# Four fused graph layers on eight cores: the folded product in two steps, six more dummy matmuls, new step lists

## The diff under test

`set_att` becomes one step for each half of the contraction, so other steps can stand between them; `high_att` waits for both. `keep_busy` gets three more groups (4, 5, 6) of two matmuls, which go to another PSUM bank. All six step lists are new. Cut to the head of each list:

```diff
     "PE":
-        ("keep_busy", 0), ("keep_busy", 1), ("set_att", 0), ("gram", 0), ("set_vec", 0), ("keep_busy", 2),
-        ("keep_busy", 3), ("gram_turn", 0), ("gram", 1), ("att_v", 0), ("gram_turn", 1), ("set_down", 0), ("gram", 2),
-        ("att_v", 1), ("set_wo", 0), ("att_t", 0), ("att_t", 1), ("gram", 3), ("att_scores", 0), ("gram_turn", 2),
+        ("keep_busy", 0), ("keep_busy", 1), ("keep_busy", 4), ("keep_busy", 2), ("gram", 0), ("keep_busy", 3),
+        ("keep_busy", 5), ("set_att", 0), ("set_att", 1), ("gram_turn", 0), ("set_vec", 0), ("keep_busy", 6),
+        ("gram", 1), ("gram", 2), ("set_down", 0), ("gram_turn", 1), ("att_v", 0), ("att_v", 1), ("gram_turn", 2),
+        ("att_t", 0), ("att_t", 1), ("set_wo", 0), ("att_scores", 0), ("att_scores", 1), ("gram", 3), ("att_v", 2),
...
-        ("mha_turn11", 2), ("mha_wo", 1), ("last_add0", 3), ("mha_ctx", 2), ("mha_turn00", 3), ("mha_turn01", 3),
-        ("last_add1", 3), ("mha_wo_high", 2), ("mha_wo", 2), ("mha_turn10", 3), ("mha_turn11", 3), ("last_ctx0", 3),
+        ("mha_wo", 1), ("mha_ctx", 2), ("last_add1", 3), ("last_add0", 3), ("mha_turn00", 3), ("mha_wo_high", 2),
+        ("mha_turn01", 3), ("mha_wo", 2), ("mha_turn10", 3), ("mha_turn11", 3), ("last_ctx0", 3), ("last_ctx1", 3),
     "DVE":
-        ("set_key_bias", 0), ("set_rep", 0), ("set_bias", 0), ("set_reps", 0), ("incidence", 0), ("incidence", 1),
-        ("degrees", 0), ("set_column", 0), ("rest_att", 0), ("gram_scale", 0), ("set_vec", 0), ("rest_Wv0T", 0),
-        ("degrees", 1), ("gram_scale", 1), ("incidence", 2), ("incidence", 3), ("set_down", 0), ("set_wo", 0),
+        ("set_rep", 0), ("set_reps", 0), ("incidence", 0), ("set_bias", 0), ("incidence", 1), ("degrees", 0),
+        ("gram_scale", 0), ("incidence", 2), ("set_column", 0), ("rest_att", 0), ("set_vec", 0), ("rest_Wv0T", 0),
+        ("degrees", 1), ("gram_scale", 1), ("degrees", 2), ("gram_scale", 2), ("set_down", 0), ("incidence", 3),
     "ACT":
-        ("high_att", 0), ("x_high", 0), ("high_Wv0T", 0), ("x_high", 1), ("gram_turn", 0), ("adj_high", 0),
+        ("high_att", 0), ("adj_high", 0), ("high_Wv0T", 0), ("x_high", 0), ("gram_turn", 0), ("adj_high", 1),
     "POOL":
-        ("x_rest", 0), ("x_rest", 1), ("x_rest", 2), ("x_rest", 3), ("v0_rest", 0), ("v0_rest", 1),
+        ("adj_rest", 0), ("x_rest", 0), ("x_rest", 1), ("x_rest", 2), ("v0_rest", 0), ("x_rest", 3),
     "SP":
-        ("load_bv3", 0), ("load_folded", 0), ("load_adjT", 0), ("load_folded", 1), ("load_adjT", 1),
-        ("load_Wv0T", 0), ("load_xT", 0), ("load_xT", 1), ("load_WdownT", 0), ("load_adjT", 2), ("load_adjT", 3),
-        ("load_xT", 2), ("load_WoT", 0), ("load_xT", 3), ("load_rows", 0), ("load_W2", 0), ("load_x", 0),
+        ("load_bv3", 0), ("load_adjT", 0), ("load_adjT", 1), ("load_folded", 0), ("load_folded", 1),
+        ("load_adjT", 2), ("load_Wv0T", 0), ("load_WdownT", 0), ("load_xT", 0), ("load_xT", 1), ("load_xT", 2),
+        ("load_xT", 3), ("load_WoT", 0), ("load_adjT", 3), ("load_x", 0), ("load_rows", 0), ("load_x", 1),
...
             def keep_busy(s):
                 pe.wait_ge(fill_ready, 1)
-                for _ in range(6 if s == 0 else 3):
-                    mm(bank(0, 0), fill[:, 0:P], fill[:])
+                for _ in range((6, 3, 3, 3, 2, 2, 2)[s]):
+                    mm(bank(NS - 1, 0) if s > 3 else bank(0, 0), fill[:, 0:P], fill[:])
 
-            def set_att(s):
+            def set_att(o):
                 pe.wait_ge(column_ready, 1)
-                for o in range(C):
-                    pe.wait_ge(folded_in[o], 16)
-                    for m in range(C):
-                        last = mm(bank(NS - 2, m)[:, 0:D + 2], wk0[:, o, chunk(m)], wq0[:, o, :], o, C)
+                pe.wait_ge(folded_in[o], 16)
+                for m in range(C):
+                    last = mm(bank(NS - 2, m)[:, 0:D + 2], wk0[:, o, chunk(m)], wq0[:, o, :], o, C)
                 last.then_inc(att_mm, 1)
...
                     if name == "att":
-                        act.wait_ge(att_mm, 1)
+                        act.wait_ge(att_mm, C)
```

More of the change, by code:

```diff
@@ L73 @@
 ORDER = {
-    "PE": [("keep_busy", 0), ("keep_busy", 1), ("set_att", 0), ("gram", 0), ("set_vec", 0), ("keep_busy", 2),
-        ("keep_busy", 3), ("gram_turn", 0), ("gram", 1), ("att_v", 0), ("gram_turn", 1), ("set_down", 0), ("gram", 2),
-        ("att_v", 1), ("set_wo", 0), ("att_t", 0), ("att_t", 1), ("gram", 3), ("att_scores", 0), ("gram_turn", 2),
-        ("att_scores", 1), ("gram_turn", 3), ("att_v", 2), ("att_v", 3), ("att_out_high", 0), ("att_out_high", 1),
-        ("att_out", 0), ("att_out", 1), ("att_t", 2), ("att_t", 3), ("att_scores", 2), ("att_scores", 3),
-        ("gcn_ax", 0), ("gcn_ax", 1), ("gcn_1_high", 0), ("att_out_high", 2), ("gcn_1", 0), ("att_out", 2),
[6 rows of a table removed]
[L86 to L94, removed]
[9 rows of a table removed]
@@ L104 @@
-    "DVE": [("set_key_bias", 0), ("set_rep", 0), ("set_bias", 0), ("set_reps", 0), ("incidence", 0), ("incidence", 1),
-        ("degrees", 0), ("set_column", 0), ("rest_att", 0), ("gram_scale", 0), ("set_vec", 0), ("rest_Wv0T", 0),
-        ("degrees", 1), ("gram_scale", 1), ("incidence", 2), ("incidence", 3), ("set_down", 0), ("set_wo", 0),
-        ("degrees", 2), ("gram_scale", 2), ("degrees", 3), ("gram_scale", 3), ("att_exp", 0), ("att_exp", 1),
[11 rows of a table removed]
-        ("hyper_down", 1), ("hyper_down", 2), ("hyper_y", 1), ("rest_WoT", 0), ("hyper_x", 3), ("hyper_y", 2),
[18 rows of a table removed]
@@ L138 @@
-    "ACT": [("high_att", 0), ("x_high", 0), ("high_Wv0T", 0), ("x_high", 1), ("gram_turn", 0), ("adj_high", 0),
-        ("gram_turn", 1), ("att_v", 0), ("v0_high", 0), ("x_high", 2), ("att_v", 1), ("v0_high", 1), ("x_high", 3),
-        ("att_t", 0), ("att_t", 1), ("att_exp", 0), ("gram_turn", 2), ("att_exp", 1), ("gram_turn", 3),
-        ("adj_high", 1), ("high_W1", 0), ("e0_high", 0), ("e0_high", 1), ("adj_high", 2), ("att_v", 2), ("att_v", 3),
-        ("v0_high", 2), ("high_W2", 0), ("high_W3", 0), ("att_t", 2), ("att_t", 3), ("att_exp", 2), ("att_exp", 3),
[8 rows of a table removed]
-        ("squares0", 2), ("squares1", 2), ("mha_xt", 0), ("gm_high", 3), ("mha_q", 0), ("y2_high", 1), ("hyper_x", 3),
[6 rows of a table removed]
+    "PE": [("keep_busy", 0), ("keep_busy", 1), ("keep_busy", 4), ("keep_busy", 2), ("gram", 0), ("keep_busy", 3),
+        ("keep_busy", 5), ("set_att", 0), ("set_att", 1), ("gram_turn", 0), ("set_vec", 0), ("keep_busy", 6),
+        ("gram", 1), ("gram", 2), ("set_down", 0), ("gram_turn", 1), ("att_v", 0), ("att_v", 1), ("gram_turn", 2),
+        ("att_t", 0), ("att_t", 1), ("set_wo", 0), ("att_scores", 0), ("att_scores", 1), ("gram", 3), ("att_v", 2),
+        ("att_out_high", 0), ("att_out", 0), ("gram_turn", 3), ("att_out_high", 1), ("att_out", 1), ("att_v", 3),
+        ("att_t", 2), ("att_t", 3), ("att_scores", 2), ("gcn_ax", 0), ("gcn_ax", 1), ("att_scores", 3),
[7 rows of a table added]
+        ("hyper_up_high", 1), ("gcn_2a", 3), ("hyper_down_high", 0), ("hyper_down", 0), ("hyper_square", 0),
+        ("gcn_3s_high", 3), ("gcn_3s", 3), ("hyper_up01", 1), ("hyper_x", 2), ("gcn_3a_high", 3), ("gcn_3a", 3),
+        ("hyper_up23", 1), ("hyper_out_high", 0), ("hyper_out", 0), ("hyper_up_high", 2), ("hyper_up01", 2),
+        ("hyper_up23", 2), ("hyper_x", 3), ("hyper_down_high", 1), ("hyper_down", 1), ("mha_xt", 0),
+        ("hyper_down_high", 2), ("hyper_square", 1), ("hyper_down", 2), ("hyper_square", 2), ("mha_qk_high", 0),
+        ("hyper_up_high", 3), ("hyper_up01", 3), ("mha_qk01", 0), ("mha_qk23", 0), ("hyper_out_high", 1),
+        ("hyper_out", 1), ("mha_v", 0), ("hyper_out_high", 2), ("hyper_up23", 3), ("mha_scores0", 0),
+        ("hyper_out", 2), ("mha_xt", 1), ("hyper_down_high", 3), ("mha_scores1", 0), ("mha_qk_high", 1),
+        ("mha_qk01", 1), ("mha_qk23", 1), ("hyper_down", 3), ("hyper_square", 3), ("mha_v", 1), ("mha_xt", 2),
[9 rows of a table added]
@@ new lines @@
+    "DVE": [("set_rep", 0), ("set_reps", 0), ("incidence", 0), ("set_bias", 0), ("incidence", 1), ("degrees", 0),
+        ("gram_scale", 0), ("incidence", 2), ("set_column", 0), ("rest_att", 0), ("set_vec", 0), ("rest_Wv0T", 0),
+        ("degrees", 1), ("gram_scale", 1), ("degrees", 2), ("gram_scale", 2), ("set_down", 0), ("incidence", 3),
+        ("set_wo", 0), ("att_exp", 0), ("degrees", 3), ("att_exp", 1), ("gram_scale", 3), ("att_out", 0),
+        ("x0_means", 0), ("x0_stats", 0), ("att_out", 1), ("x0_means", 1), ("x0_stats", 1), ("x0_norm", 0),
+        ("x0_norm", 1), ("att_exp", 2), ("rest_W1", 0), ("gcn_ax", 0), ("gcn_ax", 1), ("rest_W2", 0), ("att_exp", 3),
[8 rows of a table added]
+        ("x2_norm", 0), ("hyper_x", 3), ("square_sum", 1), ("square_sum", 2), ("hyper_down", 1), ("rest_Wv3T", 0),
+        ("hyper_down", 2), ("mha_xt", 0), ("hyper_y", 1), ("hyper_y", 2), ("hyper_out", 1), ("x2_means", 1),
[18 rows of a table added]
```

(17 more changed lines are left out.)

## What the kernel has to compute

```python
# x (64, 128, 256), adj (64, 128, 128), float32
def attention(x):             # L0
    weight = adj * exp((x @ Wq.T + bq) @ (x @ Wk.T + bk).T)
    return weight / weight.sum(2) @ (x @ Wv.T + bv)
def gcn(x):                   # L1
    x = relu(adj @ (x @ W1) + b1)
    x = relu(adj @ (x @ W2) + b2)
    return adj @ (x @ W3) + b3
def hyper(x):                 # L2, H = (adj != 0), w = first row of adj
    conv = lambda x, W, b: Dinv * (H @ (Binv * (H.T @ (x @ W.T)))) + b
    return conv(layer_norm(relu(conv(x, Wup, bup))) * gamma + beta, Wdown, bdown) + x
def mha(x):                   # L3, 8 heads of 32
    scores = (q @ k.T) * 32 ** -0.5 * (2 * adj)
    return (softmax(scores) @ v) @ Wo.T + bo
for layer in (attention, gcn, hyper, mha):
    x = layernorm(x + layer(x))
```

## Where the time went without the edit

| | |
|---|---|
| time, median of 2 runs | 151.23 us (151.07 to 151.39) |
| the profiled execution: its time, its span | 150.08 us, 148.3 us |
| spans of the 8 cores | 147.6 to 148.3 us |
| TensorE busy | 139.4 us (94%) |
| VectorE busy | 128.2 us (86%) |
| ScalarE busy | 112.1 us (76%) |
| GpSimd busy | 89.0 us (60%) |
| inputs read, outputs written | 7.36 MB, 1.05 MB |

### Profiler output for the unedited kernel

The page is one execution under the profiler, slowest core; times in us unless marked ns, Lnnn a source line. Parts: engine busy times, 40 slices in busy tenths (PEclk is TensorE's granted clock), DMA queues, the critical chain, the costliest instruction groups (busy, mean ns, idle before and its releaser), DMA issues.

```text
span 148.3 us, 3293 instructions; the slowest of 8 cores (147.6 to 148.3 us)
## 1 busy us (share of the span) xinstructions
PE 139.4 (94%) x1183; PEld 129.0 (87%) x1183; DVE 128.2 (86%) x341; ACT 112.1 (76%) x329; POOL 89.0 (60%) x97
## 2 busy tenths in 40 slices
PE   5899999999999999999999999899999999989970
PEld 4498989999999999999999999689889789757850
DVE  5899999398997796599888889798989999999994
ACT  3053685978759978795989259799999999999530
POOL 2016367794996015884998159994589379352541
PEclk9999999999999999999999999999999999999999
DMA  2999899100000100110001000000000000200123
GB/s 28 261 279 326 229 299 361 67 0 7 0 0 4 27 9 0 38 42 0 0 0 40 0 0 0 4 2 0 0 4 0 0 4 0 73 2 4 35 71 106
DMA packets 5184, 8.61 MB, mean 58 GB/s; under 512 B 688, under 2 KB 2992, under 8 KB 5168
## 3 DMA queue, kind: packets, MB, share of 16 engines
q1 hardware_dynamic: 5168, 8.41, 19.1%
HBM read 7.36 MB, written 1.05 MB: 57 GB/s over the span
## 4 chain that ended last, share of the span: by engine, by line
PE 68%; DVE 19%; DMA 3%; POOL 2%; issue 2%; ACT 2%; SPq 1%; DVEq 0%
PE ps L421 59%; DMA folded<-in_weights 3%; PE ps L735 3%; DVE pr L1181 2%; PE ps L766 2%; DVE mx L1187 2%; PE ps L676 1%; DVE x L1129 1%; DVE split L1044 1%; DVE st L1120 1%; POOL f_rest L1286 1%; DVE x L1172 1%; DVE rows L1050 1%; DVE var L1124 1%; PE ps L761 1%
## 5 line engine op out<-in xcount | busy, mean ns | idle before, releaser
L948 ACT ACTIVATE pr<-pr,mx 128x128 f32<-128x128 f32 x64 | 25.0, 405 | 0.2 <-DVE mx L1187 0.2
L1290 POOL TENSOR_TENSOR x<-x,rows 128x512 f32<-128x512 f32 x16 | 20.6, 1288 | 3.8 <-PE ps L421 3.8
L1335 POOL TENSOR_TENSOR pr<-pr,den 128x512 f32<-128x512 f32 x14 | 14.4, 1041 | 11.0 <-DVE den L1192 11.0
L1135 DVE TENSOR_TENSOR z_rest<-ps,z_high 128x512 fp32r<-128x512 f32 x16 | 10.8, 687 | 4.2 <-ACT ps L901 2.0
L1280 POOL TENSOR_TENSOR xT_rest<-xT,xT_high 128x512 fp32r<-128x512 f32 x4 | 5.6, 1399 | 14.1 <-ACT xT_high L844 14.1
L1129 DVE TENSOR_SCALAR x<-x,st,rstd 128x256 f32<-128x256 f32 x24 | 11.8, 535 | 2.3 <-POOL rstd L1322 2.1
L1322 POOL TENSOR_TENSOR rstd<-var,neg_half 128x2 f32<-128x2 f32 x12 | 9.3, 772 | 7.2 <-DVE var L1124 6.6
L948 ACT ACTIVATION_READ_ACCUMULATOR pr<-pr,mx 128x1 f32 x64 | 13.0, 203 | 0.0
L1317 POOL TENSOR_TENSOR up_rest<-upT,up_high 128x512 fp32r<-128x512 f32 x8 | 10.5, 1319 | 2.7 <-ACT upT L915 2.6
L1181 DVE SCALAR_TENSOR_TENSOR pr<-ps,adjB 128x512 f32<-128x512 f32 x16 | 10.5, 680 | 0.3 <-PE ps L421 0.2
L1187 DVE TENSOR_REDUCE mx<-pr 128x4 f32<-128x512 f32 x16 | 10.5, 675 | 0.1
(11 more groups left out here) (215 smaller groups left out, 536.6 us busy)
## 6 DMA issues: line engine op xcount, KB each, us to landing
split<-in_weights SPq DMA_DIRECT2D x4, 512.0 KB, 12.7
xT<-in_xT SPq DMA_DIRECT2D x4, 256.0 KB, 7.2
x<-in_x SPq DMA_DIRECT2D x4, 256.0 KB, 13.2
out_x<-x SPq DMA_DIRECT2D x8, 128.0 KB, 1.8
split<-in_weights SPq DMA_DIRECT2D x1, 516.0 KB, 7.9
folded<-in_weights SPq DMA_DIRECT2D x2, 256.0 KB, 4.8
adjT<-in_adjT SPq DMA_DIRECT2D x4, 128.0 KB, 6.4
split<-in_weights SPq DMA_DIRECT2D x2, 256.0 KB, 10.0
```

The lines of the kernel that those rows point to most:

```text
L948: act.activation(pr[s][:, b, k, :], pr[s][:, b, k, :], ACT.Exp, bias=mx[s][:, b, k:k + 1], accum_out=den[s][:, b, 0, k:k + 1]).then_inc(ex ...
L1135: dve.tensor_tensor(part_rest[s][:], halves(s, k), part[s][:], ALU.subtract).then_inc(done, 1)
L1290: pool.tensor_tensor(t[s][:], t[s][:], row.unsqueeze(1).broadcast_to([P, GB, D]), ALU.add).then_inc(done, 1)
L1335: pool.tensor_tensor(pr[s][:, b, heads], pr[s][:, b, heads], den[s][:, b, 1, heads].unsqueeze(2).broadcast_to([P, HB, P]), ALU.mult).then_ ...
```

## Forecast, written ahead of the run

The prediction took TensorE as the bound, idle 8.9 of 148.3 us. Set-up +0.55, later waits -0.9 and tail -0.4 gave about -0.75 us, from 151.23 to 150.5 us, range 148.4 to 152.3.

## Measured

The edit cost 1.3% of the run time.

| | before | after |
|---|---|---|
| time, median | 150.48 us (10 runs) | 152.63 us (11 runs) |
| ratio, 95% interval | | 1.013 [1.010, 1.016] |
| TensorE busy | 139.4 us | 142.5 us |
| VectorE busy | 128.2 us | 129.8 us |
| ScalarE busy | 112.1 us | 111.3 us |

The kernel became about 2.0 us slower (0.013 x 150.48); further runs of the kernel before brought its own median from 151.23 to 150.48 us.

The account below looks back on a forecast made before the run.

Parts of the forecast that it names:

- The matmuls stay the same: Whole kernel: matmuls unchanged, so new step lists win only idle time, at most 2.5 us ahead of the tail.
- The set-up: At the start: six added dummies cost 1.65 us, may cover 0.7 + 0.4 us of waits; +0.55 us, no transposed-input stall.
- The later waits: TensorE's later waits for a normalised tile and GpSimd's softmax products: two thirds of 1.4 us won, -0.9 us.
- The tail: End of the kernel, 4.6 us of idle TensorE: last products and norms change places only locally, -0.4 us.
- The way to the other side: From 100 us on: a poorly placed step stalls three nearly full engines, 3 us or more, to about 154.5 us.

## Review

### Why the prediction missed: the new order made pauses of its own

The forecast was 150.5 us from 151.23, a gain of 0.75 us; the kernel went from 150.48 to 152.63 us, 1.013 [1.010, 1.016], a loss of 2.0.

**The main cause** is the new order of the steps from about 29 us on, in the lists of all engines together. It brings TensorE to nine steps a little before their inputs are ready, and each time the engine stops for 0.1 to 0.4 us. Measured between points before which both kernels have done the same steps, TensorE needs 18.29 in place of 17.34 us for the stretch from 29 to 46 us, 39.22 in place of 38.55 for that to 85 us, and 58.51 in place of 58.36 for the rest: 1.8 us in sum. The pauses at the nine steps, less those of the kernel before, add up to the first two of these losses (0.95 and 0.67 us).

That the order does it, and not a late set-up, was shown by joining parts of both kernels. The stretch from 46 to 85 us took 38.5 us whenever the old order ran there and 39.2 whenever the new one did, in all nine further runs, six of which joined old and new lists, at about 22, 29 or 46 us. With the set-up of before ahead of the new order, the pauses stood at the same nine steps, each within 0.02 us in the median. With the new set-up ahead of the old order, which then started 2.7 us late, none of them was there, and the stretch from 29 to 46 us took 17.59 us. With the old order put back from 46 us on alone, the kernel took 1.006 [1.003, 1.009] times the time before, about half of the loss taken back. Two open ends: the kernels joined at 29 us lost 1 to 3 us at the joint itself, so their times don't divide the loss, and which engine's list makes a pause was not tested.

**"The matmuls stay the same, so new lists can win only idle time, at most 2.5 us."** This is the step that failed. It took the idle time as a stock that can only be drawn from. A list also makes idle time, and here it made more than it removed. The waits that the step counted did shrink, from 4.2 to 2.6 us (the five that it named make 4.0; a sixth of 0.2 us, for VectorE's `pr`, stands in the same list); but the weight loads fell from 29.30 to 28.31 us in the window from 18.5 to 48 us, and from 41.97 to 41.50 us in that from 48 to 90 us.

**The set-up: +1.65 us for six dummies less 1.1 us of waits covered, +0.55 us; no stall for the transposed input.** Right in sign and about in size. The start of the work at 29 us came 0.70 us later in the one profiled execution than in the other; but that of the kernel before was 0.4 us under its median (150.08 against 150.48 us), and of the 2.0 us lost the order's 1.8 leave about 0.2 us for the set-up (an estimate). No wait for the transposed input appeared. Leaving the six dummies out moved that start back by 0.55 us on the median core, but this couldn't be had: the slowest core waited for its operands instead, or ran at a lower mean clock (0.982 to 0.984, against 0.991 or more with the dummies), and the kernel took 1.017 [1.014, 1.020] times the time before.

**The later waits: two thirds of 1.4 us won, -0.9 us.** The two waits named (0.7 us for a normalised tile, 0.7 for GpSimd's softmax products) went, both from the part behind 85 us. In their place came one of 0.7 us for ScalarE's `v` and short pauses, and that part still lost 0.15 us; from 29 us on the balance is 1.8 us lost, so the term had the wrong sign.

**The tail: -0.4 us.** It stayed: from the start of TensorE's last step to the end both kernels take 4.9 us.

**The way to the other side: a badly placed step in the stage from 100 us on, +3 us.** The side was right, and badly placed steps were the kind of cause; place and size were wrong. A stall did come in that stage (0.7 us for ScalarE's `v`; TensorE was busy 19.25 in place of 19.94 of 20 us from 100 us on), but from 85 us on only 0.15 us was lost in all, and 1.6 us between 29 and 85 us.

One contributor could be seen and taken away, without a gain. GpSimd's new list puts a subtraction of 128x516 right behind the operation that releases VectorE's norms; the subtraction starts 0.06 us ahead of the norms, and these take 1.69 in place of 0.73 us. With it held until the norms were done, the norms took 0.73 us, but the kernel took 1.006 [1.004, 1.009] times the time before, against 1.009 [1.006, 1.012] for the change as it is on another chip with a like clock. On both chips TensorE was granted 0.81 of its clock from about 22 us on, and on the second the change as it is has the pause behind these norms on one core of eight only. So what the collision costs at the full clock wasn't measured, and what taking away a single pause would bring back stays open.

### What to carry to other kernels

Where an engine is over 90% busy with fixed lists on every engine, a reordering is not bounded by the waits that it removes: steps that just miss their inputs cost 0.1 to 0.4 us each here, and neither the list of waits nor the matmuls' busy time shows them. Compare the weight loads' busy time in equal windows, and the lengths between points before which both kernels have done the same steps. A part of a list put in from another version cost 1 to 3 us at the joint in four of five joined kernels here, so cut where both versions have done the same steps on every engine, or nearly.

### What the runs showed of the hardware

- Some VectorE operations are stretched beside a GpSimd subtraction or addition that started first: 0.88 us on 128x2, where 0.17 was seen otherwise, 1.77 in place of 0.68 us on 128x512, and 1.69 in place of 0.73 us for two of 128x256. Others aren't: a subtraction of 128x512 that reads PSUM took its usual 0.68 us beside one of GpSimd's.
- On two of the chips all eight cores were granted 0.81 of TensorE's clock from about 22 us on, for 5 to 7 us on four cores and 15 on the four others, in every trace taken there, and TensorE was busy meanwhile (14.00 of 14.00 us on one core, from 23 to 37 us); the kernel before took 152.1 us there against 150.5 to 150.8 elsewhere.
